# A graph layer on eight cores: the first branch of tiles 3 to 6 multiplied in full fp32, and the rounding of tiles 1, 2, 7 and 8 shared by three engines

## The chip, the cores and the metric

The kernel runs on all 8 NeuronCores of one Trainium2 chip. Each core computes 512 of the 4096 rows of the output and exchanges nothing with the others. The time is the device time in microseconds (us) of the slowest core. Five engines work side by side in a core: TensorE (PE) multiplies, VectorE (DVE), ScalarE (ACT) and GpSimd (POOL) do elementwise work, and SyncE (SP) issues the transfers (DMAs). PEld is TensorE's weight load, which overlaps its products.

## The reference, cut to what matters

```python
def _cxin_conv(x, a, eps, W, b):           # two branches: x1 = x, x2; the same matrix a = adj
    ax = a @ x                             # 4096x4096 by 4096x128, fp32
    h = ax + (1.0 + eps[0]) * ax
    for i in range(3):
        h = relu(h @ W[i].T + b[i])
    return h
out1 = _cxin_conv(x,  adj, eps1, W1, b1)
out2 = _cxin_conv(x2, adj, eps2, W2, b2)
y = layernorm(x + concatenate((out1, out2), axis=1) @ Wm.T + bm)
```

Nearly all of the work is the two products `adj @ x1` and `adj @ x2`, and nearly all of the bytes are `adj`: a core reads its own 512 rows of it, 8 MB.

## The kernel before, in words

A core's part of `adj` is laid out transposed, in 32 tiles of 128 nodes. One tile row holds 128 columns of x1, 128 of x2 and 512 of `adj`. The first 20 tiles (`FULL`) come whole, 128x768 or 384 KB each. The last 12 come in two blocks each: x1, x2 and the first 256 columns of `adj`, and later the other 256 columns. So there are 44 transfers, all issued by SP in order into `raw`, a ring of 10 buffers. The first 10 are issued at once. Each later one waits until the tile 10 places earlier has been used: by PE for tile 0, by DVE (`lo_ready`) for all others.

**Products.** PE multiplies at its fast rate in the type fp32r. To keep the accuracy of fp32 each operand is split into a rounded part `hi` and a rest `lo = raw - hi`, and each tile and branch takes three products: hi by hi, lo of x by hi of `adj`, hi of x by lo of `adj`. In the rows they read `ps_ax<-hi`, `ps_ax<-hi,lo` and `ps_ax<-lo,hi`, in that order, with two of each (one for a branch). Line 477 issues them all. Tile 0 alone is multiplied in full fp32 straight from `raw` (line 549), which needs no split; the trace shows two records for each of its two products.

**Who splits.** For tiles 1 to 7 (`X_ON_DVE` = 8 is the first that differs) DVE rounds the 256 columns of x (line 332), POOL rounds the first 128 columns of `adj` (line 197) and ACT the other 384 (line 227). From tile 8 on ACT does all rounding, x in line 225 and `adj` in line 227. DVE makes both rests, of x in line 338 and of `adj` in line 345. POOL also copies the core's own rows of x out of tiles 0 to 3 (line 205), and when the small parameters have landed it adds a bias to them, `x_res` in line 211.

**Order.** Every engine's order is written out by hand. PE takes the tiles one after the other: for tile t it waits for `hi`, multiplies twice, waits for the rest of x, multiplies twice, waits for the rest of `adj` and multiplies twice. Ahead of tile 0 it runs 7 bf16 products on constants (`WARM`, line 544), whose result is not used. After the 20 full tiles come the 12 first halves (`ps_half`), then the 12 second halves with the layers of the finished half between them, and an end of small products and the layer norm.

Of the kernel before, what the change touches and what calls it, by code (L numbers as in the profile page):

```python
# [9 lines left out]
def graph_layer_kernel(nc, full, first, second, params, out):  # L10
# [5 lines left out]
    F32, F32R, BF16 = mybir.dt.float32, mybir.dt.float32r, mybir.dt.bfloat16  # L16
# [6 lines left out]
    D = (full.shape[2] - W) // 2  # L23
    CT, HT = W // P, HW // P
    BLOCK = 2 * D + W
    LAYERS = (params.shape[1] - 3 * D - 2) // (2 * D + 2)
    RAW, SPLIT = 10, 20
    EPS = 1e-5
    WARM = 7
    X_ON_DVE, POOL_COLS = 8, 128  # L30


    SMALL_AT, LAYERS_AT, MERGE_AT = 10, (TILES + 3, TILES + 5), TILES + 8
# [12 lines left out]
    X0, A0, H2 = 0, 2 * D, 2 * D + HW  # L46

    ctx = ExitStack()
    with ctx:
        def sb(name, shape, dt=F32):  # L50
            return ctx.enter_context(nc.sbuf_tensor(name, shape, dt))

        def pb(name):
            return ctx.enter_context(nc.psum_tensor(name, [P, W], F32))

        def sem(name):
            return ctx.enter_context(nc.semaphore(name))

        raw = sb("raw", [P, RAW, BLOCK])
        hi = sb("hi", [P, SPLIT, BLOCK], F32R)  # L60
        lo = sb("lo", [P, SPLIT, BLOCK], F32R)
# [33 lines left out]
        ps_ax = [pb(f"ps_ax{b}") for b in range(2)]  # L95
# [6 lines left out]
        raw_landed = [sem(f"raw_landed{s}") for s in range(RAW)]  # L102
# [10 lines left out]
        first_x_hi_ready = sem("first_x_hi_ready")  # L113
        first_cols_ready = sem("first_cols_ready")
# [5 lines left out]
        hi_ready = sem("hi_ready")  # L120
        lo_ready = sem("lo_ready")
        tile_used = sem("tile_used")
        part_ready = sem("part_ready")
        half_done = [sem(f"half_done{b}") for b in range(2)]
        ax_done = [sem(f"ax_done{b}") for b in range(2)]
# [17 lines left out]
        def block_cols(i):  # L143

            return slice(0, BLOCK) if i < FULL else slice(0, H2) if i < TILES else slice(H2, BLOCK)

        def block_slot(i):

            return (i if i < TILES else i - REST) % SPLIT

        def adj_cols(i):

            cols = block_cols(i)
            return slice(max(cols.start, A0), cols.stop)
# [4 lines left out]
        @block.sync  # L159
        def _(sp):  # L160
            for i in range(BLOCKS):
                if i == SMALL_AT:
                    sp.dma_start(par[:, small:], params[:, small:]).then_inc(small_landed, 16)
                for b in range(2):
                    if i == LAYERS_AT[b]:
                        cols = branch_cols(b)
                        sp.dma_start(par[:, cols], params[:, cols]).then_inc(layers_landed[b], 16)
                if i == MERGE_AT:
                    sp.dma_start(par[:, w_cols:small], params[:, w_cols:small]).then_inc(merge_landed, 16)
                if i == RAW:  # L170

                    sp.wait_ge(tile_used, 1)
                elif i > RAW:

                    sp.wait_ge(lo_ready, i - RAW)
                if RAW <= i < RAW + CT:

                    sp.wait_ge(x_own_taken, i - RAW + 1)
                source = full[i] if i < FULL else first[i - FULL] if i < TILES else second[i - TILES]
                sp.dma_start(raw[:, i % RAW, block_cols(i)], source).then_inc(raw_landed[i % RAW], 16)  # L180


            sp.wait_ge(y_out_ready, HT)
            sp.dma_start(out[:, 0:HT, :], y_out[:, 0:HT, :]).then_inc(first_stored, 16)
            for t in range(HT):
                sp.wait_ge(end_out_ready[t], 1)
            sp.dma_start(out[:, HT:, :], y_out[:, HT:, :]).then_inc(stored, 16)
            sp.wait_ge(first_stored, 16)
            sp.wait_ge(stored, 16)


        @block.gpsimd
        def _(pool):
            def split_hi(i):

                pool.wait_ge(raw_landed[i], 16)
                nc.gpsimd.tensor_copy(hi[:, i, A0:A0 + POOL_COLS],  # L197
                                      raw[:, i, A0:A0 + POOL_COLS]).then_inc(first_cols_ready, 1)

            for t in range(CT):  # L200

                if t > 0:
                    split_hi(t)
                pool.wait_ge(raw_landed[t], 16)
                nc.gpsimd.tensor_copy(x_own[:, t, :], raw[:, t, X0:X0 + D]).then_inc(x_own_taken, 1)
            for i in range(CT, X_ON_DVE):
                split_hi(i)

            pool.wait_ge(small_landed, 16)
            pool.wait_ge(x_own_taken, CT)  # L210
            nc.gpsimd.tensor_tensor(x_res[:], x_own[:], bm[:, None, :].broadcast_to([P, CT, D]),
                                    ALU.add).then_inc(x_res_ready, 1)
# [3 lines left out]
        def _(act):  # L216
            def split_hi(i):

                act.wait_ge(raw_landed[i % RAW], (i // RAW + 1) * 16)
                if SPLIT <= i < TILES:  # L220

                    act.wait_ge(tile_used, i - SPLIT + 1)
                r, s = i % RAW, block_slot(i)
                if X_ON_DVE <= i < TILES:
                    nc.scalar.activation(hi[:, s, X0:A0], raw[:, r, X0:A0], ACT.Copy).then_inc(x_hi_ready, 1)  # L225
                cols = adj_cols(i) if i >= X_ON_DVE else slice(A0 + POOL_COLS, BLOCK)
                nc.scalar.activation(hi[:, s, cols], raw[:, r, cols], ACT.Copy).then_inc(hi_ready, 1)  # L227

            def relu(half, b, l):
# [35 lines left out]
            for i in range(1, PART_AT):  # L265
                split_hi(i)
# [6 lines left out]
            for i in range(PART_AT, TILES + 3):  # L273
                split_hi(i)
            round_weights(0)
            for i in range(TILES + 3, TILES + 5):
                split_hi(i)
# [47 lines left out]
        def _(dve):  # L325
            def split_lo(i):

                r, s = i % RAW, block_slot(i)
                if i < X_ON_DVE:

                    dve.wait_ge(raw_landed[r], 16)
                    nc.vector.tensor_copy(hi[:, s, X0:A0], raw[:, r, X0:A0]).then_inc(first_x_hi_ready, 1)  # L332
                    dve.wait_ge(first_x_hi_ready, i)
                if i < TILES:
                    if i >= X_ON_DVE:

                        dve.wait_ge(x_hi_ready, i - X_ON_DVE + 1)
                    nc.vector.tensor_tensor(lo[:, s, X0:A0], raw[:, r, X0:A0], hi[:, s, X0:A0].bitcast(F32),  # L338
                                            ALU.subtract).then_inc(x_lo_ready, 1)

                dve.wait_ge(hi_ready, i)
                if i < X_ON_DVE:
                    dve.wait_ge(first_cols_ready, i)
                cols = adj_cols(i)
                nc.vector.tensor_tensor(lo[:, s, cols], raw[:, r, cols], hi[:, s, cols].bitcast(F32),  # L345
                                        ALU.subtract).then_inc(lo_ready, 1)
# [78 lines left out]
            for i in range(1, EPS_AT):  # L425
                split_lo(i)
# [3 lines left out]
            for i in range(EPS_AT, TILES + 3):  # L430
                split_lo(i)
            weights_low(0)
            split_lo(TILES + 3)
            dve.wait_ge(two_eps_ready, 1)
            scale_half(0)
# [37 lines left out]
        def _(pe):  # L473
            def product(dst, x_part, adj_part, b, t, cols, start=False, stop=False, reopened=False):

                s, x = t % SPLIT, slice(X0 + b * D, X0 + (b + 1) * D)
                return nc.tensor.matmul(dst, x_part[:, s, x], adj_part[:, s, cols], start=start, stop=stop,  # L477
                                        skip_group_check=reopened)
# [63 lines left out]

            for _ in range(WARM):
                nc.tensor.matmul(ps_z[0][:], warm[:, 0:P], warm, start=True, stop=True)  # L544
# [3 lines left out]
            for b in range(2):  # L548
                last = nc.tensor.matmul(ps_ax[b][:], raw[:, 0, X0 + b * D:X0 + (b + 1) * D], raw[:, 0, A0:],  # L549
                                        start=True, stop=False)  # L550
            last.then_inc(tile_used, 1)

            for t in range(1, FULL):

                if t < X_ON_DVE:
                    pe.wait_ge(first_x_hi_ready, t)
                    pe.wait_ge(first_cols_ready, t)

                for x_part, adj_part, ready in ((hi, hi, hi_ready), (lo, hi, x_lo_ready), (hi, lo, lo_ready)):
                    pe.wait_ge(ready, t)  # L560
                    for b in range(2):
                        last = product(ps_ax[b][:], x_part, adj_part, b, t, slice(A0, BLOCK),
                                       stop=t == FULL - 1 and adj_part is lo)
                last.then_inc(tile_used, 1)
# [27 lines left out]
            for t in range(HT):  # L592
                pe.wait_ge(end_h_ready[t], LAYERS + 1)
                nc.tensor.matmul(ps_m_end[t][:, 0:D], h[1][:, 1, t * P:(t + 1) * P], wm_cen[:, 1, :],
                                 start=False, stop=True).then_inc(end_m_done[t], 1)
# [44 lines left out]
```

## Time and profile before

Three runs took 65.12 us in the median (65.06 to 65.79). The profiled execution took 65.58 us, which is 1.78 us more than its span of 63.8 us; a span runs from a core's first instruction to its last.

| | profiled execution |
|---|---|
| time | 65.58 us |
| span of the slowest core (core 5) | 63.8 us |
| spans of the other cores | 62.6 to 63.8 us |
| PE busy | 56.4 us, 88% |
| DVE busy | 46.6 us, 73% |
| ACT busy | 39.9 us, 62% |
| POOL busy | 6.1 us, 10% |

A row of a timeline shows the start, the length, the engine with its line, the operation with what it writes and reads, and in square brackets how long the engine had been idle and what ended that. Consecutive equal instructions are merged; "x2" is then two of them. As PE's products overlap in the records, the time of one product is read from the distance between starts, not from the length.

### The profile page before, as it was taken

What the parts mean: (1) busy time and instruction counts of PE and PEld (TensorE: products, weight loads), DVE (VectorE), ACT (ScalarE), POOL (GpSimd) and SP (SyncE); (2) the same over time, 40 slices, a digit from 0 to 9 for tenths busy, and PEclk for the clock granted to TensorE, in tenths of its full rate; (3) what the DMA queues carried; (4) which work ended last, traced back from release to release, by engine and by line L of the source; (5) the groups of instructions that cost most, each with busy time, mean ns of one, the idle gap of its engine ahead of it and who ended that gap; (6) DMA issues with size and microseconds to landing.
All of it is one profiled execution on the core that took longest, in us unless ns stands there. A gap on an engine that the chain in (4) does not pass through costs nothing.

```text
span 63.8 us, 1019 instructions; the slowest of 8 cores (62.6 to 63.8 us)
## 1 busy us (share of the span) xinstructions
PE 56.4 (88%) x321; PEld 46.3 (73%) x321; DVE 46.6 (73%) x130; ACT 39.9 (62%) x102; POOL 6.1 (10%) x16
## 2 busy tenths in 40 slices
PE   5949598978998999999999999999999999999500
PEld 1312455647885888888888999999999999989300
DVE  0000887949999999789799996988895939746840
ACT  5300333324779188679669989883998863677740
POOL 1010555223162000000000000000000000000000
PEclk9999999999999999999999999999999999999999
DMA  0598999999999999999999899898700000000022
GB/s 0 141 314 218 293 295 256 266 335 347 328 361 368 329 287 291 340 311 277 358 371 334 256 250 313 257 337 229 222 0 10 0 0 0 0 0 0 0 82 82
DMA packets 7204, 13.49 MB, mean 212 GB/s; under 512 B 800, under 2 KB 3104, under 8 KB 7200
## 3 DMA queue, kind: packets, MB, share of 16 engines
q1 hardware_dynamic: 7200, 13.44, 69.0%
q8 instruction: 2, 0.03, 0.2%
q14 instruction: 2, 0.02, 0.1%
HBM read 13.18 MB, written 0.26 MB: 211 GB/s over the span
## 4 chain that ended last, share of the span: by engine, by line
PE 62%; DMA 17%; DVE 11%; SPq 3%; issue 2%
PE ps_ax L477 38%; DMA raw<-in_full 17%; PE ps_half L477 14%; DVE lo L345 6%; SPq L180 3%; PE ps_z L518 2%; PE ps_m L530 1%; DVE hi L332 1%; PE ps_z L539 1%; PE ps_z L508 1%; PE ps_z L510 1%; PE ps_z L509 1%; PE ps_half L539 1%; DVE lo L338 1%; DVE y L378 1%
## 5 line engine op out<-in xcount | busy, mean ns | idle before, releaser
L227 ACT ACTIVATE hi<-raw 128x256 fp32r<-128x256 f32 (+2 forms) x43 | 20.3, 484 | 10.9 <-DMA raw<-in_full 10.5
L345 DVE TENSOR_TENSOR lo<-raw,hi 128x256 fp32r<-128x256 f32 (+1 forms) x43 | 24.2, 571 | 0.6
L477 PE MATMUL ps_ax<-hi 128*128 128x512 f32 (+1 forms) x62 | 19.1, 358 | 1.6 <-ACT hi L227 1.6
L477 PE MATMUL ps_ax<-lo,hi 128*128 128x512 f32 (+1 forms) x62 | 18.7, 351 | 0.2 <-DVE lo L345 0.2
L477 PE MATMUL ps_ax<-hi,lo 128*128 128x512 f32 (+1 forms) x62 | 18.5, 349 | 0.0
L477 PEld LDWEIGHTS ps_ax<-hi 128*128 128x128 f32 x62 | 11.3, 189 | 5.1 <-DVE hi L332 4.0
L338 DVE TENSOR_TENSOR lo<-raw,hi 128x256 fp32r<-128x256 f32 x31 | 13.0, 421 | 1.6 <-ACT hi L225 1.1
L477 PEld LDWEIGHTS ps_ax<-lo,hi 128*128 128x128 f32 x62 | 11.6, 189 | 2.2 <-DVE lo L345 0.6
L225 ACT ACTIVATE hi<-raw 128x256 fp32r<-128x256 f32 x24 | 9.9, 414 | 4.8 <-DMA raw<-in_full 4.0
L477 PEld LDWEIGHTS ps_ax<-hi,lo 128*128 128x128 f32 x62 | 11.7, 189 | 1.6
L332 DVE CAST hi<-raw 128x256 fp32r<-128x256 f32 x7 | 2.1, 304 | 7.4 <-DMA raw<-in_full 7.3
L477 PE MATMUL ps_half<-lo,hi 128*128 128x256 f32 x24 | 6.8, 283 | 0.0
L477 PE MATMUL ps_half<-hi,lo 128*128 128x256 f32 x24 | 6.8, 283 | 0.0
L477 PE MATMUL ps_half<-hi 128*128 128x256 f32 x24 | 6.8, 283 | 0.0
L232 ACT ACTIVATE h_half<-ps_z,par 128x256 f32<-128x256 f32 x9 | 4.1, 470 | 2.2 <-PE ps_z L518 1.4
L477 PEld LDWEIGHTS ps_half<-hi 128*128 128x128 f32 x24 | 4.6, 192 | 0.0
L477 PEld LDWEIGHTS ps_half<-hi,lo 128*128 128x128 f32 x24 | 4.6, 192 | 0.0
L477 PEld LDWEIGHTS ps_half<-lo,hi 128*128 128x128 f32 x24 | 4.6, 192 | 0.0
L360 DVE TENSOR_TENSOR h_lo<-h_half,h_hi 128x256 fp32r<-128x256 f32 x6 | 2.5, 424 | 1.9 <-ACT h_hi L235 1.6
L544 PE MATMUL ps_z<-const-bfloat16-1.0 128*128 128x512 bf16 x7 | 3.0, 602 | 0.8 <-PEq L633 0.8
L197 POOL CAST hi<-raw 128x128 fp32r<-128x128 f32 x7 | 2.8, 405 | 7.1 <-DMA raw<-in_full 7.1
L549 PE MATMUL ps_ax<-raw 128*128 128x512 f32 x4 | 2.0, 619 | 0.8 <-DMA raw<-in_full 0.8
(60 smaller groups left out, 46.3 us busy)
## 6 DMA issues: line engine op xcount, KB each, us to landing
raw<-in_full SPq DMA_DIRECT2D x20, 384.0 KB, 10.8
raw<-in_first SPq DMA_DIRECT2D x12, 256.0 KB, 7.4
raw<-in_second SPq DMA_DIRECT2D x12, 128.0 KB, 5.0
par<-in_params SPq DMA_DIRECT2D x2, 192.0 KB, 5.7
out<-y_out SPq DMA_DIRECT2D x2, 128.0 KB, 1.8
par<-in_params SPq DMA_DIRECT2D x1, 128.0 KB, 4.5
par<-in_params SPq DMA_DIRECT2D x1, 68.0 KB, 11.3
```

Source lines behind the costliest of these rows:

```text
L180: sp.dma_start(raw[:, i % RAW, block_cols(i)], source).then_inc(raw_landed[i % RAW], 16)
L197: nc.gpsimd.tensor_copy(hi[:, i, A0:A0 + POOL_COLS], raw[:, i, A0:A0 + POOL_COLS]).then_inc(first_cols_ready, 1)
L225: nc.scalar.activation(hi[:, s, X0:A0], raw[:, r, X0:A0], ACT.Copy).then_inc(x_hi_ready, 1)
L227: nc.scalar.activation(hi[:, s, cols], raw[:, r, cols], ACT.Copy).then_inc(hi_ready, 1)
L232: nc.scalar.activation(h[half][:, b, :], ps_z[b][:, 0:HW], ACT.Relu, bias=bias(b, l)).then_inc(h_ready[half][b], 1)
L332: nc.vector.tensor_copy(hi[:, s, X0:A0], raw[:, r, X0:A0]).then_inc(first_x_hi_ready, 1)
L338: nc.vector.tensor_tensor(lo[:, s, X0:A0], raw[:, r, X0:A0], hi[:, s, X0:A0].bitcast(F32), ALU.subtract).then_inc(x_lo_ready, 1)
L345: nc.vector.tensor_tensor(lo[:, s, cols], raw[:, r, cols], hi[:, s, cols].bitcast(F32), ALU.subtract).then_inc(lo_ready, 1)
L360: nc.vector.tensor_tensor(h_lo[:, b, :], h[0][:, b, :], h_hi[:, b, :].bitcast(F32), ALU.subtract).then_inc(h_lo_ready[b], 1)
L477: return nc.tensor.matmul(dst, x_part[:, s, x], adj_part[:, s, cols], start=start, stop=stop, skip_group_check=reopened)
L544: nc.tensor.matmul(ps_z[0][:], warm[:, 0:P], warm, start=True, stop=True)
L549: last = nc.tensor.matmul(ps_ax[b][:], raw[:, 0, X0 + b * D:X0 + (b + 1) * D], raw[:, 0, A0:], start=True, stop=False)
```

## The change

- In tiles 3 to 6 (`PLAIN_TILES`) branch 1 is multiplied in full fp32 from `raw`, as in tile 0, as soon as the tile has landed and ahead of the tile's other products. Branch 2 keeps its three products. DVE rounds and subtracts only x2 (128 columns) there.
- SP waits for that fp32 product as well (`raw_used`) before it refills the buffer of such a tile.
- POOL rounds its 128 columns of `adj` in tiles 1, 2, 7 and 8 (`POOL_TILES`) alone; in tiles 3 to 6 ACT rounds all 512.
- DVE rounds x up to tile 8 instead of tile 7.
- 8 products on constants instead of 7.

```diff
-    WARM = 7
-    X_ON_DVE, POOL_COLS = 8, 128
+    WARM = 8
+    X_ON_DVE, PLAIN_TILES, POOL_TILES, POOL_COLS = 9, (3, 4, 5, 6), (1, 2, 7, 8), 128
...
+                if i - RAW in PLAIN_TILES:
+                    sp.wait_ge(raw_used, PLAIN_TILES.index(i - RAW) + 1)
...
-                cols = adj_cols(i) if i >= X_ON_DVE else slice(A0 + POOL_COLS, BLOCK)
+                cols = slice(A0 + POOL_COLS, BLOCK) if i in POOL_TILES else adj_cols(i)
...
+                x = slice(X0 + D if i in PLAIN_TILES else X0, A0)
...
-                    nc.vector.tensor_copy(hi[:, s, X0:A0], raw[:, r, X0:A0]).then_inc(first_x_hi_ready, 1)
+                    nc.vector.tensor_copy(hi[:, s, x], raw[:, r, x]).then_inc(first_x_hi_ready, 1)
...
+                if t in PLAIN_TILES:
+                    pe.wait_ge(raw_landed[t], 16)
+                    nc.tensor.matmul(ps_ax[0][:], raw[:, t, X0:X0 + D], raw[:, t, A0:],
+                                     start=False, stop=False).then_inc(raw_used, 1)
...
-                    for b in range(2):
+                    for b in range(1 if t in PLAIN_TILES else 0, 2):
```

On PE, this is tile 3 before: six products, the first of them behind the rounding of POOL, ACT and DVE. `ps_ax0` belongs to branch 1, `ps_ax1` to branch 2.

```order
L477 MATMUL ps_ax0<-hi 128x512 [waits hi_ready,first_cols_ready,first_x_hi_ready]
L477 MATMUL ps_ax1<-hi 128x512
L477 MATMUL ps_ax0<-hi,lo 128x512 [waits x_lo_ready]
L477 MATMUL ps_ax1<-hi,lo 128x512
L477 MATMUL ps_ax0<-lo,hi 128x512 [waits lo_ready]
L477 MATMUL ps_ax1<-lo,hi 128x512
```

And these are tiles 3 and 4 of the change:

```order
L567 MATMUL ps_ax0<-raw 128x512 [waits raw_landed3]
L486 MATMUL ps_ax1<-hi 128x512 [waits hi_ready,first_x_hi_ready]
L486 MATMUL ps_ax1<-hi,lo 128x512 [waits x_lo_ready]
L486 MATMUL ps_ax1<-lo,hi 128x512 [waits lo_ready]
L567 MATMUL ps_ax0<-raw 128x512 [waits raw_landed4]
L486 MATMUL ps_ax1<-hi 128x512 [waits hi_ready,first_x_hi_ready]
L486 MATMUL ps_ax1<-hi,lo 128x512 [waits x_lo_ready]
L486 MATMUL ps_ax1<-lo,hi 128x512 [waits lo_ready]
```

The first product of such a tile now waits for the landing alone; three fp32r products of branch 1 became one fp32 product.

On DVE, these are tiles 2 and 3 of the change, the rounding of x, its rest and the rest of `adj` for each:

```order
L341 CAST hi<-raw 128x256 [waits raw_landed2]
L347 TENSOR_TENSOR lo<-raw,hi 128x256 [waits first_x_hi_ready]
L354 TENSOR_TENSOR lo<-raw,hi 128x512 [waits first_cols_ready,hi_ready]
L341 CAST hi<-raw 128x128 [waits raw_landed3]
L347 TENSOR_TENSOR lo<-raw,hi 128x128 [waits first_x_hi_ready]
L354 TENSOR_TENSOR lo<-raw,hi 128x512 [waits hi_ready]
```

Before, every tile from 1 to 7 read as tile 2 does here. In tiles 3 to 6 the first two instructions are half as wide, and the third no longer waits for POOL (`first_cols_ready`).

## Rows read from the trace of the kernel before

**Rows 1.** The page: busy time of each engine, share of the span, instructions

```profile
PE 56.4 (88%) x321; PEld 46.3 (73%) x321; DVE 46.6 (73%) x130; ACT 39.9 (62%) x102; POOL 6.1 (10%) x16
```

**Rows 2.** The cores: span of each, and mean granted clock of TensorE

```profile
core 4: 63.8 us, clock 0.987
core 5: 63.8 us, clock 1.000
...
core 7: 63.4 us, clock 1.000
```

**Rows 3.** The chain that ended last, core 5: start, length, what

```profile
18.36 1.73 DVE lo L345
...
20.12 15.71 PE ps_ax L477 x68
```

**Rows 4.** Timeline of core 5, PE, from 0 to 21 us

```profile
0.78 2.98 PE L544 MATMUL ps_z<-const-bfloat16-1.0 128*128 128x512 bf16 x7 [0.78 <-PEq L633]
4.57 1.99 PE L549 MATMUL ps_ax<-raw 128*128 128x512 f32 x4 [0.81 <-DMA raw<-in_full]
...
14.61 0.70 PE L477 MATMUL ps_ax<-hi 128*128 128x512 f32 x2 [0.63 <-ACT hi L227]
...
18.84 0.62 PE L477 MATMUL ps_ax<-hi 128*128 128x512 f32 x2
...
20.12 0.73 PE L477 MATMUL ps_ax<-lo,hi 128*128 128x512 f32 x2 [0.21 <-DVE lo L345]
20.69 0.62 PE L477 MATMUL ps_ax<-hi 128*128 128x512 f32 x2
```

**Rows 5.** Timeline of core 5, weight loads of tile 0's fp32 products

```profile
5.11 0.19 PEld L549 LDWEIGHTS ps_ax<-raw 128*128 128x128 f32 x1 [0.24 <-issue]
5.54 0.19 PEld L549 LDWEIGHTS ps_ax<-raw 128*128 128x128 f32 x1 [0.24 <-issue]
```

**Rows 6.** Timeline of core 5, ACT, tiles 5 to 8

```profile
13.94 0.52 ACT L227 ACTIVATE hi<-raw 128x384 fp32r<-128x384 f32 x1 [1.73 <-DMA raw<-in_full]
14.94 0.53 ACT L227 ACTIVATE hi<-raw 128x384 fp32r<-128x384 f32 x1 [0.48 <-DMA raw<-in_full]
...
16.81 0.42 ACT L225 ACTIVATE hi<-raw 128x256 fp32r<-128x256 f32 x1 [0.40 <-DMA raw<-in_full]
17.14 0.61 ACT L227 ACTIVATE hi<-raw 128x512 fp32r<-128x512 f32 x1
```

**Rows 7.** Timeline of core 5, DVE, tiles 7 and 8

```profile
16.68 0.28 DVE L332 CAST hi<-raw 128x256 fp32r<-128x256 f32 x1
...
17.34 0.68 DVE L345 TENSOR_TENSOR lo<-raw,hi 128x512 fp32r<-128x512 f32 x1
17.94 0.42 DVE L338 TENSOR_TENSOR lo<-raw,hi 128x256 fp32r<-128x256 f32 x1
18.27 1.79 DVE L345 TENSOR_TENSOR lo<-raw,hi 128x512 fp32r<-128x512 f32 x1
```

**Rows 8.** Timeline of core 5, POOL

```profile
18.10 1.42 POOL L211 TENSOR_TENSOR x_res<-x_own,par 128x512 f32<-128x512 f32 x1 [1.88 <-DMA par<-in_params]
```

**Rows 9.** Timeline of core 4, PE, DVE and POOL around tiles 4 and 8

```profile
13.26 0.70 PE L477 MATMUL ps_ax<-hi 128*128 128x512 f32 x2 [0.24 <-ACT hi L227]
...
20.69 0.63 PE L477 MATMUL ps_ax<-hi 128*128 128x512 f32 x2
...
17.94 1.52 DVE L338 TENSOR_TENSOR lo<-raw,hi 128x256 fp32r<-128x256 f32 x1
...
17.88 1.30 POOL L211 TENSOR_TENSOR x_res<-x_own,par 128x512 f32<-128x512 f32 x1 [1.66 <-DMA par<-in_params]
```

**Rows 10.** Timeline of core 7, PE

```profile
4.59 3.78 PE L549 MATMUL ps_ax<-raw 128*128 128x512 f32 x4 [0.67 <-DMA raw<-in_full]
7.38 1.84 PE L477 MATMUL ps_ax<-hi 128*128 128x512 f32 x2
...
40.87 0.38 PE L477 MATMUL ps_half<-hi 128*128 128x256 f32 x1 [0.30 <-DVE lo L345]
```

More of the change, by code:

```diff
@@ L122, in graph_layer_kernel @@
         tile_used = sem("tile_used")
+        raw_used = sem("raw_used")
         part_ready = sem("part_ready")
@@ L200, in _ @@
             for t in range(CT):
-                if t > 0:
+                if t in POOL_TILES:
                     split_hi(t)
@@ L206, in _ @@
             for i in range(CT, X_ON_DVE):
-                split_hi(i)
+                if i in POOL_TILES:
+                    split_hi(i)
             pool.wait_ge(small_landed, 16)
@@ L337, in split_lo @@
                         dve.wait_ge(x_hi_ready, i - X_ON_DVE + 1)
-                    nc.vector.tensor_tensor(lo[:, s, X0:A0], raw[:, r, X0:A0], hi[:, s, X0:A0].bitcast(F32),
+                    nc.vector.tensor_tensor(lo[:, s, x], raw[:, r, x], hi[:, s, x].bitcast(F32),
                                             ALU.subtract).then_inc(x_lo_ready, 1)
                 dve.wait_ge(hi_ready, i)
-                if i < X_ON_DVE:
-                    dve.wait_ge(first_cols_ready, i)
+                if i in POOL_TILES:
+                    dve.wait_ge(first_cols_ready, POOL_TILES.index(i) + 1)
                 cols = adj_cols(i)
@@ L553, in _ @@
             for t in range(1, FULL):
+                if t in PLAIN_TILES:
+                    pe.wait_ge(raw_landed[t], 16)
+                    nc.tensor.matmul(ps_ax[0][:], raw[:, t, X0:X0 + D], raw[:, t, A0:],
+                                     start=False, stop=False).then_inc(raw_used, 1)
                 if t < X_ON_DVE:
                     pe.wait_ge(first_x_hi_ready, t)
-                    pe.wait_ge(first_cols_ready, t)
+                if t in POOL_TILES:
+                    pe.wait_ge(first_cols_ready, POOL_TILES.index(t) + 1)
                 for x_part, adj_part, ready in ((hi, hi, hi_ready), (lo, hi, x_lo_ready), (hi, lo, lo_ready)):
                     pe.wait_ge(ready, t)
-                    for b in range(2):
+                    for b in range(1 if t in PLAIN_TILES else 0, 2):
                         last = product(ps_ax[b][:], x_part, adj_part, b, t, slice(A0, BLOCK),
```

## The prediction

> **What bounds the kernel now.** I read the page first, then the cores, the chain of waits, and the timelines of PE, DVE, ACT and POOL up to 21 us. PE is busy 88% of the span, DVE 73%, ACT 62% [rows 1]. The reader is to see that this share hides two regimes. Cores 4 and 5 set the time with 63.8 us each, core 7 follows with 63.4 [rows 2]. On core 5 the chain runs through PE from 20.12 us on, with 15.71 us for 68 products, and just before that through one DVE instruction of line 345 [rows 3]. So from 20.12 us to the end the order of PE's own products sets the time. Before that PE stands idle several times: it waits for landings and for the rounding behind them [rows 4]. Whatever the change brings must make PE start tile 9 earlier than at 20.69 us, the last row there. What comes after is untouched.
>
> Why 20.69? POOL computes x_res from 18.10 to 19.52 us, as soon as its parameters have landed [rows 8]. The DVE instruction that starts behind it, the rest of `adj` of tile 8, takes 1.79 us instead of the 0.68 us of the same instruction one tile earlier [rows 7]. It ends at 20.06, and PE's third pair of products of tile 8 starts at 20.12 [rows 4]. Without that wait it would have started at 18.84 + 4 x 0.23 = 19.76. On core 4 POOL runs from 17.88 to 19.18 us, DVE's rest of x of tile 8 takes 1.52 us, and PE starts tile 9 at 20.69 as well [rows 9].
>
> **The change part by part.** The sum is made for core 5 in the profiled execution (65.58 us, which is 0.46 us above the median of 65.12).
>
> *PE, products.* 15.71 us for 68 gives 0.231 us for an fp32r product of 512 columns [rows 3], so branch 1 of a tile costs 3 x 0.231 = 0.69 us. A full fp32 product consists of two halves with 0.43 us from one to the next [rows 5], so 0.86 us. Each of the tiles 3 to 6 adds 0.17 us of PE work, 0.68 us in all. Where PE is idle anyway, this is hidden. Where it isn't, it is paid in full.
>
> *PE, waits.* Tile 5 had landed at 13.92, since ACT began it at 13.94 [rows 6], but PE began at 14.61 after 0.63 us of idle time [rows 4]. Now its fp32 product starts at 13.95 and ends at 14.81. The rounded 512 columns are ready by 13.94 + 0.65 = 14.59, so the three products of branch 2 follow without a wait, to 15.50. Tile 6 takes 0.86 + 0.69 = 1.55 us, to 17.05. Tile 7 takes six products, 1.39 us, to 18.44 instead of 18.84 [rows 4]. That is 0.40 us earlier: 0.66 us from the start, less 0.17 us for each of tiles 5 and 6, is 0.32; the other 0.08 are small pauses of PE that the rows contain (4.23 us for three tiles from 14.61 to 18.84) and my count does not.
>
> *DVE.* An instruction of line 345 with 512 columns takes 0.60 us from start to start (17.34 to 17.94), one of line 338 with 256 takes 0.33 (17.94 to 18.27) [rows 7], so 128 columns are worth 0.13 us. The rounding and the rest of x together take 0.66 us for 256 columns each (16.68 to 17.34) [rows 7]. In tiles 3 to 6 both are half as wide, which saves between 0.13 us (if the rounding has a fixed price) and 0.33 us (if neither has). I take 0.26, as the slope of the two rows gives it. Tile 8 gains an instruction: its rounding of x comes from ACT to DVE and costs 0.33 us. So on core 5, tile 5's last instruction waits for ACT and starts at 14.60; tile 6's at 15.60, again behind ACT (14.94 + 0.65 [rows 6]); then tile 7 from 16.20 to 17.46, and tile 8's rounding and rest of x to 18.12. The rest of `adj` of tile 8 would start at 18.12 to 18.2, against 18.27 before.
>
> *x_res against DVE.* Nothing in the change moves the landing that releases POOL. POOL has rounded tile 8 well before (landed by 16.81, when ACT took it [rows 6]). x_res starts at 18.10 again [rows 8], so DVE's instruction at 18.12 or later is caught again. If being caught costs the 1.11 us that it cost before (1.79 less 0.68 [rows 7]), it ends 0.07 to 0.15 us earlier than 20.06. The row also fits a block that ends with POOL's instruction: 19.52 plus 0.54 us is 20.06 [rows 7, 8]. Then the end stays where it is.
> The Trainium skill (SBUF — State Buffer, Summary: rules for kernel authors) states this second form: with two SBUF inputs on DVE against a GpSimd instruction that reads SBUF, the second to issue "fully blocks until the first finishes". By that rule the change gains nothing on this core, by the fixed surcharge it gains 0.07 to 0.15 us; the trace's 1.79 us agrees with both.
>
> PE reaches the third pair of tile 8 at 18.44 + 0.92 = 19.36 us, and waits there for 0.7 us instead of 0.37. **Its gain of 0.40 us is given back.** Saving on core 5: 0 to 0.15 us. On core 4 the caught instruction becomes the next one on DVE, the rest of `adj`, since DVE is earlier by some 0.3 us; it ends at 19.18 + 0.54 = 19.72 instead of about 20.05, and the core gains up to 0.3 us [rows 9]. Core 5 then sets the time alone.
>
> *ACT.* In tiles 3 to 6 it rounds 512 columns, 0.61 us instead of 0.52 [rows 6]. PE covers these 0.09 us with the fp32 product, and DVE with its half-width x work down to the waits counted above. In tile 8 ACT drops the 256 columns of x and does 384 of `adj`, 0.5 us less than 1.0, at a place where it runs ahead.
>
> *POOL.* Four roundings fall away and one is added. The chance of small DVE collisions falls; none is on the chain.
>
> *Warm-up.* Seven products run from 0.78 to 3.76, 0.43 us apart, which is the lower level of the clock, 1.2 GHz. An eighth ends at 4.19, before tile 0 is taken at 4.57 [rows 4]. On a core whose tile 0 lands earlier it delays tile 0 by at most 0.43 us, ahead of idle time of PE. Price 0 to 0.43 us; I take 0, nearest to core 5's row.
>
> *New waits.* SP's wait for the fp32 product stands behind its wait for `lo_ready` of the same tile. On core 5 that product ends at 14.81, the rest at 15.2, so SP's queue (tiles 13 to 16 and all behind them) is not held up. PE's wait for the landing comes before all other waits of the tile, and holds up nothing that could have run.
>
> **Sum.** 65.58 - 0.1 = 65.5 us in this execution, and so 65.0 us for the median.
>
> **The rivals.**
> *A. DVE slips past x_res.* I put DVE's decisive start at 18.12 to 18.2 against 18.10. If it saves 0.1 us more, the instruction goes first and ends at 18.8. PE is not stopped in tile 8, and starts tile 9 at 18.44 + 1.39 = 19.83: 0.86 us less on core 5. But core 7 then stands at 63.4 us or more, so the kernel gains 0.4 to 0.8 us: 64.3 to 64.7, say 64.5. For it: the small margin. Against it: this has to happen on each of the late cores.
> *B. A core without idle time pays.* Core 7 ran at the lower clock until about 9.0 us (3.78 us for tile 0, 1.84 us for the first pair of tile 1), and from 4.59 to 40.87 us PE shows no idle time [rows 10]. There the 0.68 us are paid, and 0.30 come back at 40.87, where it waited for late data: 63.4 + 0.38 = 63.8 us, level with core 5. If the landings of such a core are also a little later, or the 0.30 us do not come back, the kernel is slower: +0.3 to +0.7, 65.4 to 65.8. It decides from the point where the fully busy core is less than 0.68 us ahead of the slowest. Against it: the eighth warm-up product shortens the 0.67 us of idle time ahead of tile 0 that this core had.
> *C. The fp32 products run at half rate.* At 1.2 GHz each costs 1.72 us instead of 0.86. If PE's clock fell in these tiles, up to 4 x 0.86 = 3.4 us would be added where nothing hides them: 66.5 to 68.5. Core 5's tile 0 speaks against it: its last halves ran at the higher level.
> That the change doesn't do what it says can't be: the order shows one fp32 product in the place of three.
>
> **How the numbers follow.** Forecast (nothing, 64.8 to 65.3): 0.55. A: 0.22. B: 0.18. C: 0.05. The likeliest gives 65.0 us. The range reaches over A and B, 64.3 to 65.8, and leaves C and the ends of A and B out. About 2% (1.3 us) is what a measurement of this kernel can tell from no change. Faster by more would need all 0.86 us and more on every late core: 0.02. Slower by more is C: 0.04. Within 2%: 0.94.
>
> **What would show it.** In the timeline of the slowest core: fp32 products about 0.86 us each, starting with the landing, in tiles 3 to 6; PE at tile 8 some 0.4 us earlier; a DVE instruction of 1.4 to 1.9 us beside x_res; PE waiting for it in tile 8, longer than 0.21 us of idle; tile 9 at 20.5 to 20.7 us. I am wrong if the long DVE instruction belongs to tile 9 or PE passes it without waiting (A), if the slowest core shows no idle time of PE from tile 1 on (B), or if the fp32 halves stand 0.85 us apart (C).

## The result

The changed kernel is slower: 65.77 us in the median of 12 runs (65.25 to 66.72), against 65.12 us for the kernel before in the same session. The ratio of the two is 1.0083, with a 95% interval of 1.0058 to 1.0109, so about 0.5 us. This is under the 2% that I called measurable, and yet clear of the noise. The forecast was 65.0 us, slightly faster: 65.77 us lies inside its range of 64.3 to 65.8 us, and the time moved the other way. Some executions of any of these kernels fall into a second, slower state; the ratios leave them out and the medians don't, so the two can differ by 0.2 us.

The profiled execution took 65.45 us, with a span of 63.6 us. It happens to be a quick one and about as long as the profiled execution of before (65.58 us). So the two traces can't be compared by their length. They are compared by place.

The page and the cores of the changed kernel:

```profile
span 63.6 us, 1011 instructions; the slowest of 8 cores (62.6 to 63.6 us)
...
PE 58.1 (91%) x318; PEld 45.9 (72%) x318; DVE 45.5 (72%) x131; ACT 39.6 (62%) x101; POOL 4.9 (8%) x13
```

```profile
core 3: 63.4 us, clock 0.994
...
core 7: 63.6 us, clock 1.000
```

PE is busy 1.7 us longer than in [rows 1], DVE 1.1 us less. The slowest core is now core 7. Its chain of waits:

```profile
3.68 11.22 DMA raw<-in_full
14.93 0.64 ACT hi L235
...
18.32 1.80 DVE lo L354
20.16 15.71 PE ps_ax L486 x68
```

The reader sees the picture of [rows 3] again. PE's own order starts at 20.16 us here and at 20.12 before, and right ahead of it stands the same DVE instruction. The PE timeline of core 7, from tile 3 on:

```profile
10.20 1.12 PE L567 MATMUL ps_ax<-raw 128*128 128x512 f32 x2
...
11.92 1.02 PE L567 MATMUL ps_ax<-raw 128*128 128x512 f32 x2
...
13.47 1.02 PE L567 MATMUL ps_ax<-raw 128*128 128x512 f32 x2
13.93 0.79 PE L486 MATMUL ps_ax<-hi 128*128 128x512 f32 x1
...
15.03 1.04 PE L567 MATMUL ps_ax<-raw 128*128 128x512 f32 x2
...
16.67 0.70 PE L486 MATMUL ps_ax<-hi 128*128 128x512 f32 x2
...
18.36 0.62 PE L486 MATMUL ps_ax<-hi 128*128 128x512 f32 x2
18.82 0.62 PE L486 MATMUL ps_ax<-hi,lo 128*128 128x512 f32 x2
20.16 0.73 PE L486 MATMUL ps_ax<-lo,hi 128*128 128x512 f32 x2 [0.71 <-DVE lo L354]
20.73 0.62 PE L486 MATMUL ps_ax<-hi 128*128 128x512 f32 x2
```

The tiles 4, 5 and 6 start 1.55 us apart, as 0.86 + 0.69 said. Tile 8 starts at 18.36, before tile 8 of [rows 4] on core 5 (18.84), but PE then stands idle for 0.71 us instead of 0.21 and takes tile 9 at 20.73.

The same can be read core by core, from the starts of tiles 7 and 9. In the mean of the eight cores tile 7 starts at 16.63 us, against 16.89 before, and tile 9 at 19.89, against 19.87: the gain is given back. But not by the cores of before. Cores 4 and 5, at 20.69 us before, now start tile 9 at 19.90 and 19.34. Cores 3 and 7, undisturbed at 19.32 and 19.64 before, now start it at 20.46 and 20.73. Tile 9 on core 3, before and after:

```profile
19.32 0.61 PE L477 MATMUL ps_ax<-hi 128*128 128x512 f32 x2
...
19.90 0.72 PE L486 MATMUL ps_ax<-lo,hi 128*128 128x512 f32 x2 [0.82 <-DVE lo L354]
20.46 0.63 PE L486 MATMUL ps_ax<-hi 128*128 128x512 f32 x2
```

DVE and POOL of core 7 in the changed kernel show what PE waits for:

```profile
14.93 0.23 DVE L341 CAST hi<-raw 128x128 fp32r<-128x128 f32 x1 [0.60 <-DMA raw<-in_full]
15.19 0.29 DVE L347 TENSOR_TENSOR lo<-raw,hi 128x128 fp32r<-128x128 f32 x1
15.59 0.69 DVE L354 TENSOR_TENSOR lo<-raw,hi 128x512 fp32r<-128x512 f32 x1
16.20 0.38 DVE L341 CAST hi<-raw 128x256 fp32r<-128x256 f32 x1
...
16.96 0.78 DVE L354 TENSOR_TENSOR lo<-raw,hi 128x512 fp32r<-128x512 f32 x1
17.66 0.28 DVE L341 CAST hi<-raw 128x256 fp32r<-128x256 f32 x1
17.98 0.42 DVE L347 TENSOR_TENSOR lo<-raw,hi 128x256 fp32r<-128x256 f32 x1
18.32 1.79 DVE L354 TENSOR_TENSOR lo<-raw,hi 128x512 fp32r<-128x512 f32 x1
```

```profile
15.95 0.48 POOL L203 CAST hi<-raw 128x128 fp32r<-128x128 f32 x1 [5.39 <-DMA raw<-in_full]
16.89 0.30 POOL L203 CAST hi<-raw 128x128 fp32r<-128x128 f32 x1 [0.46 <-DMA raw<-in_full]
18.07 1.49 POOL L219 TENSOR_TENSOR x_res<-x_own,par 128x512 f32<-128x512 f32 x1 [0.87 <-DMA par<-in_params]
```

The instruction at 17.66 is the one that the change adds in tile 8. Without it the rest of `adj` would have started at about 18.00 (18.32 less the 0.32 us from 17.66 to 17.98), just ahead of POOL's x_res at 18.07. With it, it starts at 18.32 and takes 1.79 us.

For all experiments below I read one more number from PE's timelines: the distance from the start of tile 7 to the start of tile 9, as a mean of the eight cores of the profiled execution. Two undisturbed tiles take 2.72 us (12 products of 0.227 us; no core of any run is more than 0.01 us below it). Before the change the mean is 2.98 us, after it 3.26. On core 7 of the changed kernel it is 4.06 us: of the 1.34 us beyond 2.72, 1.01 us are lost in tile 8 and 0.33 us already in tile 7, where the rests also come late.

### The profile page after: what moved, and what is told of

It is laid out like the page before. It is cut to its first block, busy times and chain, and to the rows that moved or that the text cites. A ratio compares the mean times of both kernels' runs of the same rounds, so it can differ in the third digit from the quotient of the medians.

```text
span 63.6 us, 1011 instructions; the slowest of 8 cores (62.6 to 63.6 us)
## 1 busy us (share of the span) xinstructions
PE 58.1 (91%) x318; PEld 45.9 (72%) x318; DVE 45.5 (72%) x131; ACT 39.6 (62%) x101; POOL 4.9 (8%) x13
## 4 chain that ended last, share of the span: by engine, by line
PE 62%; DMA 18%; DVE 9%; SPq 4%; issue 2%; ACT 1%
PE ps_ax L486 38%; DMA raw<-in_full 18%; PE ps_half L486 14%; DVE lo L354 5%; SPq L186 4%; PE ps_z L527 2%; PE ps_m L539 1%; PE ps_z L548 1%; PE ps_z L517 1%; PE ps_z L519 1%; PE ps_z L518 1%; PE ps_half L548 1%; ACT hi L235 1%; DVE y L387 1%; DVE hi L341 1%
## 5 line engine op out<-in xcount | busy, mean ns | idle before, releaser
L354 DVE TENSOR_TENSOR lo<-raw,hi 128x256 fp32r<-128x256 f32 (+1 forms) x43 | 23.9, 568 | 0.6
L486 PE MATMUL ps_ax<-lo,hi 128*128 128x512 f32 (+1 forms) x58 | 18.0, 352 | 0.7 <-DVE lo L354 0.7
L486 PE MATMUL ps_ax<-hi,lo 128*128 128x512 f32 (+1 forms) x58 | 17.6, 346 | 0.0
L347 DVE TENSOR_TENSOR lo<-raw,hi 128x256 fp32r<-128x256 f32 (+1 forms) x31 | 12.5, 402 | 2.7 <-ACT hi L233 2.4
L486 PEld LDWEIGHTS ps_ax<-hi 128*128 128x128 f32 x58 | 10.7, 189 | 3.9 <-DVE hi L341 1.5
L486 PEld LDWEIGHTS ps_ax<-lo,hi 128*128 128x128 f32 x58 | 10.8, 189 | 3.2 <-DVE lo L354 2.0
L486 PEld LDWEIGHTS ps_ax<-hi,lo 128*128 128x128 f32 x58 | 10.9, 189 | 1.9 <-issue 0.5
L341 DVE CAST hi<-raw 128x256 fp32r<-128x256 f32 (+1 forms) x8 | 2.2, 269 | 7.3 <-DMA raw<-in_full 7.3
L553 PE MATMUL ps_z<-const-bfloat16-1.0 128*128 128x512 bf16 x8 | 3.6, 628 | 0.8 <-PEq L647 0.8
L567 PE MATMUL ps_ax<-raw 128*128 128x512 f32 x8 | 4.2, 608 | 0.0
L553 PEld LDWEIGHTS ps_z<-const-bfloat16-1.0 128*128 128x128 bf16 x8 | 1.0, 140 | 2.4 <-issue 2.4
```

The source lines that it names most:

```text
L341: nc.vector.tensor_copy(hi[:, s, x], raw[:, r, x]).then_inc(first_x_hi_ready, 1)
L347: nc.vector.tensor_tensor(lo[:, s, x], raw[:, r, x], hi[:, s, x].bitcast(F32), ALU.subtract).then_inc(x_lo_ready, 1)
L567: nc.tensor.matmul(ps_ax[0][:], raw[:, t, X0:X0 + D], raw[:, t, A0:], start=False, stop=False).then_inc(raw_used, 1)
```

## The experiments

Two theories stood against each other. **Theory P**: the added PE work of the fp32 products (0.68 us) is paid. **Theory X**: DVE's added rounding in tile 8 pushes the rest of `adj` of tile 8 under x_res. Ratios are against the kernel before in the same session, with 95% intervals. They are to be compared, not the times: the experiments were measured in three further sessions, in which the kernel before took 65.69, 65.11 and 65.02 us. To the first belong the products alone, all but the products and the two late kernels; to the second the changed kernel again, the one with the rounding back and the two middle ones; to the third the added rounding alone and the kernels with x_res on DVE. Traces of different sessions differ too: in the first, DVE reached the rest of `adj` of tile 19 at 32.2 us or later in the mean of the cores, in the others at 31.1 to 31.9 us.

| kernel | x of tile 8 by | fp32 products | x_res | ratio to before | tile 7 to 9, us |
|---|---|---|---|---|---|
| before | ACT | no | POOL, 18 us | 1 | 2.98 |
| changed | DVE | yes | POOL, 18 us | 1.0083 (1.0058 to 1.0109) | 3.26 |
| changed, again | DVE | yes | POOL, 18 us | 1.0058 (1.0022 to 1.0094) | 3.42 |
| fp32 products alone | ACT | yes | POOL, 18 us | 1.0001 (0.9962 to 1.0039) | 2.76 |
| all but the products | DVE | no | POOL, 18 us | 1.0023 (0.9986 to 1.0060) | 3.29 |
| added rounding alone | DVE | no | POOL, 18 us | 1.0060 (1.0037 to 1.0083) | 3.21 |
| changed, rounding back | ACT | yes | POOL, 18 us | 0.9974 (0.9942 to 1.0006) | 2.88 |
| before, x_res late | ACT | no | POOL, 33 us | 1.0101 (1.0056 to 1.0145) | 2.74 |
| changed, x_res late | DVE | yes | POOL, 33 us | 1.0066 (1.0030 to 1.0102) | 2.82 |
| before, x_res middle | ACT | no | POOL, 25 us | 0.9961 (0.9928 to 0.9993) | 2.73 |
| changed, x_res middle | DVE | yes | POOL, 25 us | 0.9993 (0.9954 to 1.0032) | 2.80 |
| before, x_res on DVE | ACT | no | DVE, 52 us | 0.9985 (0.9955 to 1.0016) | 2.74 |
| changed, x_res on DVE | DVE | yes | DVE, 52 us | 0.9973 (0.9945 to 1.0001) | 2.74 |
| same, rounding back | ACT | yes | DVE, 52 us | 0.9979 (0.9948 to 1.0009) | 2.77 |

### The fp32 products alone

The diffs are against the changed kernel, except those of x_res, which go into either kernel.

```diff
-    WARM = 8
+    WARM = 7
-    X_ON_DVE, PLAIN_TILES, POOL_TILES, POOL_COLS = 9, (3, 4, 5, 6), (1, 2, 7, 8), 128
+    X_ON_DVE, PLAIN_TILES, POOL_TILES, POOL_COLS = 8, (3, 4, 5, 6), (1, 2, 3, 4, 5, 6, 7), 128
```

> The kernel before with one part of the change: branch 1 of tiles 3 to 6 in full fp32. Who rounds what stays as before (DVE rounds x up to tile 7, POOL 128 columns in tiles 1 to 7), and 7 warm-up products. Theory P (products: the 0.68 us of added PE work are paid, since PE has little idle time left at tiles 4 to 6): +0.3 to +0.7 us against before. Theory X (x_res: DVE's instruction blocked by POOL's x_res now falls on tile 8 and later, because the change gives DVE an extra rounding in tile 8): this kernel lacks that rounding, so -0.2 to +0.2 us.

With the products go DVE's half-width x work in tiles 3 to 6 and the wait of SP. Measured: 65.77 us, ratio 1.0001 (0.9962 to 1.0039). No cost and no gain that these runs show. Theory P asked for +0.3 us or more; the upper end of the interval is +0.26 us. PE starts tile 7 at 17.18 us in the mean of the cores and tile 9 2.76 us later, so here nothing is given back in tile 8.

### All but the products

```diff
-    X_ON_DVE, PLAIN_TILES, POOL_TILES, POOL_COLS = 9, (3, 4, 5, 6), (1, 2, 7, 8), 128
+    X_ON_DVE, PLAIN_TILES, POOL_TILES, POOL_COLS = 9, (), (1, 2, 7, 8), 128
```

> The change without its fp32 products: all tiles take three fp32r products per branch; DVE rounds x up to tile 8, POOL rounds in tiles 1, 2, 7 and 8 alone, 8 warm-up products. Theory P: no PE work is added, so -0.1 to +0.1 us against before. Theory X: DVE has the full x work in tiles 3 to 6 and an extra rounding in tile 8, so it comes to tile 8's rest of adj 0.3 us later and is caught there on more cores: +0.2 to +0.6 us.

Measured: 65.94 us, ratio 1.0023 (0.9986 to 1.0060), which is -0.1 to +0.4 us. This is inconclusive: the interval reaches into the ranges of both theories, though the distance from tile 7 to 9 grew to 3.29 us, as Theory X has it.

### x_res held back to 33 us, in both kernels

```diff
+            pool.wait_ge(lo_ready, FULL - 1)
             pool.wait_ge(small_landed, 16)
```

> The changed kernel, with POOL's x_res held back until DVE has finished the rests of tile 19 (about 32 us), where PE is behind DVE. Theory X: the block of 1.1 us leaves tiles 8 and 9; PE loses nothing there, 0.6 us of the mean core and over 1 us of the slowest come back: 64.8 us or less, 0.3 us or more below before. Theory P: PE pays for its products all the same; x_res is worth what it is worth in the kernel before, 0.3 us: 65.4 to 65.6 us, above before.

> The kernel before with x_res held back in the same way. Its trace shows PE held up at tile 8 by 0.45 us on five of the eight cores, both of the slowest among them. Theory X: -0.3 to -0.5 us against before, and not faster than the changed kernel with x_res held back. Theory P: the same -0.3 to -0.5 us, and 0.4 to 0.7 us faster than the changed kernel with x_res held back.

Measured: the changed kernel 66.34 us, ratio 1.0066 (1.0030 to 1.0102), the kernel before 66.37 us, ratio 1.0101 (1.0056 to 1.0145). By the ratios that is +0.4 and +0.7 us. Theory X's expectation for the changed kernel, and the expectation of both theories for the kernel before, missed in sign. The +0.4 us alone would fit Theory P, but its other half did not come: the changed kernel was to stay 0.4 us or more above the kernel before, and isn't above it. (In the trace of before PE is held up on four cores, 2, 4, 5 and 6, by 0.5 us each, and not on five.) The block left tiles 8 and 9 as meant (2.82 and 2.74 us), and did more harm where it went. This is core 0 of the kernel before with x_res late, in the timelines of POOL, DVE and PE:

```profile
33.49 1.49 POOL L212 TENSOR_TENSOR x_res<-x_own,par 128x512 f32<-128x512 f32 x1 [16.73 <-DVE lo L346]
...
33.73 1.53 DVE L346 TENSOR_TENSOR lo<-raw,hi 128x256 fp32r<-128x256 f32 x1
...
49.88 0.39 PE L509 MATMUL ps_z<-h_hi,w_hi 128*128 128x256 f32 x1 [0.57 <-DVE h_lo L361]
```

and its chain of waits after the block:

```profile
42.31 0.38 DVE lo L346 x2
42.69 5.45 DMA raw<-in_second
48.16 0.42 ACT hi L228
48.57 0.36 ACT h_half L233
...
49.40 0.44 DVE h_lo L361
49.88 0.39 PE ps_z L509
```

DVE's rests free the buffers that SP refills. Stopped for 1.1 us at 33 us, DVE works without a pause until 42.7, where it frees the buffer of one of the last blocks. That block lands 5.45 us later. ACT does its rounding in order ahead of the layer's relu, and so PE waits in the layers. The last landing of a core came at 48.4 us in the mean, against 46.4 in the trace of before. Not all of these 2 us are the block's: in the two traces of the same session without it (the products alone, all but the products) the last input transfers end at about 47.1 and 47.3 us, some 1 us ahead of the late kernels. So by the traces a delay of about 1 us in the refills reaches the end of the kernel. The supply of data is a second bound close behind PE, which the forecast had treated as far away.

### The changed kernel again, and with the rounding back on ACT

```diff
-    X_ON_DVE, PLAIN_TILES, POOL_TILES, POOL_COLS = 9, (3, 4, 5, 6), (1, 2, 7, 8), 128
+    X_ON_DVE, PLAIN_TILES, POOL_TILES, POOL_COLS = 8, (3, 4, 5, 6), (1, 2, 7, 8), 128
...
-            for i in range(CT, X_ON_DVE):
+            for i in range(CT, POOL_TILES[-1] + 1):
```

> The changed kernel once more, unaltered, so that its distance from the kernel before is measured in the same call as its variants (its parts came out at 0 and +0.2 us in a call in which the kernel before itself took 65.7 us). Theory X (DVE's extra rounding in tile 8 puts the rest of adj of tile 8 under x_res on nearly every core): +0.3 to +0.6 us against before. Theory P (the added PE work is paid): +0.3 to +0.7 us. If the two parts simply add up: +0.1 to +0.2 us.

> The changed kernel with the rounding of x of tile 8 back on ACT, as in the kernel before; the fp32 products, POOL's tiles and the 8 warm-up products stay. Theory X: DVE starts the rest of adj of tile 8 0.33 us earlier, ahead of x_res on several cores; 0.2 to 0.5 us faster than the changed kernel, level with before. Theory P: no difference from the changed kernel, +0.3 us or more against before.

Measured, in one session: the changed kernel 65.61 us, ratio 1.0058 (1.0022 to 1.0094); with the rounding of one tile back on ACT 65.04 us, ratio 0.9974 (0.9942 to 1.0006). One instruction of 0.3 us, moved from DVE to ACT, is worth some 0.5 us of the whole. And the second kernel is the whole change but for this instruction, with the fp32 products, POOL's tiles, SP's wait and the eighth warm-up product: none of them leaves a cost that the runs show. The rest of tile 8's `adj` is blocked on seven of eight cores in the first and on one in the second. On the other seven of the second the block falls on the next instruction, the rest of x of tile 9. Core 0 of the second, DVE:

```profile
18.53 0.68 DVE L354 TENSOR_TENSOR lo<-raw,hi 128x512 fp32r<-128x512 f32 x1
19.14 1.52 DVE L347 TENSOR_TENSOR lo<-raw,hi 128x256 fp32r<-128x256 f32 x1
```

and its POOL:

```profile
18.57 1.80 POOL L219 TENSOR_TENSOR x_res<-x_own,par 128x512 f32<-128x512 f32 x1 [0.84 <-DMA par<-in_params]
```

Tile 8's rest of `adj` started 0.04 us ahead of x_res and was not lengthened (0.68 us). Tile 9's rest of x took 1.52 us, in a tile where PE had not arrived yet.

### The added rounding alone

```diff
-    WARM = 8
+    WARM = 7
-    X_ON_DVE, PLAIN_TILES, POOL_TILES, POOL_COLS = 9, (3, 4, 5, 6), (1, 2, 7, 8), 128
+    X_ON_DVE, PLAIN_TILES, POOL_TILES, POOL_COLS = 9, (), (1, 2, 3, 4, 5, 6, 7), 128
...
-            for i in range(CT, X_ON_DVE):
+            for i in range(CT, POOL_TILES[-1] + 1):
```

> The kernel before with one thing changed: the rounding of x of tile 8 moves from ACT to DVE (0.33 us on DVE, ahead of the rest of adj of tile 8). No fp32 product, POOL's tiles 1 to 7 and 7 warm-up products as before. Theory X: DVE comes to tile 8's rest of adj 0.33 us later and is caught there by x_res on more cores: +0.2 to +0.5 us against before. If the extra rounding costs only together with the fp32 products: 0 to +0.1 us.

Measured: 65.47 us, ratio 1.0060 (1.0037 to 1.0083). The kernel before with this one instruction moved loses 0.4 us, within the intervals all that the whole change loses. In its trace five cores are caught in tile 8: two in the rest of `adj` (cores 1 and 5), three one instruction earlier, in the rest of x (cores 2, 4 and 7). Its slowest core, core 5, in DVE, POOL and PE:

```profile
17.38 0.29 DVE L341 CAST hi<-raw 128x256 fp32r<-128x256 f32 x1
17.70 0.43 DVE L347 TENSOR_TENSOR lo<-raw,hi 128x256 fp32r<-128x256 f32 x1
18.04 1.79 DVE L354 TENSOR_TENSOR lo<-raw,hi 128x512 fp32r<-128x512 f32 x1
...
17.92 1.36 POOL L219 TENSOR_TENSOR x_res<-x_own,par 128x512 f32<-128x512 f32 x1 [1.66 <-DMA par<-in_params]
...
18.26 0.62 PE L486 MATMUL ps_ax<-hi 128*128 128x512 f32 x2
...
19.89 0.73 PE L486 MATMUL ps_ax<-lo,hi 128*128 128x512 f32 x2 [0.56 <-DVE lo L354]
20.45 0.63 PE L486 MATMUL ps_ax<-hi 128*128 128x512 f32 x2
```

Without the rounding at 17.38 the rest of `adj` would start near 17.7, before x_res at 17.92, and PE would have gone on at 19.17 (18.26 + 4 x 0.227) instead of 19.89.

### x_res held back to 25 us, in both kernels

```diff
+            pool.wait_ge(lo_ready, 13)
             pool.wait_ge(small_landed, 16)
```

> The changed kernel with x_res held back until DVE has finished tile 13 (about 25 us). Held back to 33 us it freed tiles 8 and 9 but stopped DVE where SP's refills have little in the queue, and the last landings came 1 to 2 us later. At 25 us the queue still holds transfers of several us and PE is some 1.5 us behind DVE. Theory X with this supply limit: 0.4 to 0.8 us faster than the changed kernel. Theory P: at most 0.3 us faster.

> The kernel before with x_res held back to about 25 us in the same way. Theory X: 0.2 to 0.4 us faster than before, since PE lost 0.45 us at tile 8 on five of eight cores; and no faster than the changed kernel with x_res held back. Theory P: the same gain, but the changed kernel with x_res held back stays 0.4 us or more above this one. If the supply of data bounds both: no difference from before.

Measured: the changed kernel 64.94 us, ratio 0.9993 (0.9954 to 1.0032), which is some 0.4 us better than the changed kernel by the ratios; the kernel before 65.03 us, ratio 0.9961 (0.9928 to 0.9993). So most of the loss is the collision in tiles 8 and 9, and the place of x_res costs the kernel before a little too, by its interval between 0.05 and 0.5 us. Both gains lie at the low end of what Theory X asked for, and the changed kernel stays 0.2 us above the kernel before by the ratios, half of what Theory P asked for at least; their intervals overlap.

### x_res on DVE at the centring

```diff
-            pool.wait_ge(small_landed, 16)
-            pool.wait_ge(x_own_taken, CT)
-            nc.gpsimd.tensor_tensor(x_res[:], x_own[:], bm[:, None, :].broadcast_to([P, CT, D]),
-                                    ALU.add).then_inc(x_res_ready, 1)
...
             def centre():
+                dve.wait_ge(small_landed, 16)
+                dve.wait_ge(x_own_taken, CT)
+                nc.vector.tensor_tensor(x_res[:], x_own[:], bm[:, None, :].broadcast_to([P, CT, D]),
+                                        ALU.add).then_inc(x_res_ready, 1)
```

> The kernel before with x_res computed by DVE at the start of the centring, at about 53 us, where DVE was idle 1.2 us later on, instead of by POOL at 18 us. DVE is never blocked by it. Theory X: PE's 0.45 us at tile 8 on five of eight cores are gone: -0.3 to -0.4 us against before, as with x_res held back to 25 us (-0.2 us) or a little better. If x_res matters only through the cores' spread: -0.1 us or nothing.

> The changed kernel with x_res computed by DVE at about 53 us in the same way. Theory X: all that the change loses is the collision, so this is 0.5 to 0.8 us faster than the changed kernel and within 0.2 us of the kernel before with x_res on DVE. Theory P: the fp32 products cost 0.3 us or more even without the collision, so it stays that much above the kernel before with x_res on DVE.

> The changed kernel with the rounding of x of tile 8 back on ACT and x_res on DVE at about 53 us. Without x_res in the way the 0.33 us of DVE in tile 8 should matter little: Theory X: level with the changed kernel with x_res on DVE alone, within 0.15 us, and the fastest or level with the fastest of all: -0.3 to -0.6 us against before.

Measured: 64.82, 64.80 and 64.85 us, ratios 0.9985 (0.9955 to 1.0016), 0.9973 (0.9945 to 1.0001) and 0.9979 (0.9948 to 1.0009). Without the collision neither the fp32 products nor the added rounding make a difference that these runs show, and the changed kernel is no longer slower than the kernel before. Against its own ratios of 1.0083 and 1.0058 it gained 0.5 to 0.7 us, as Theory X asked. The expected gains over the kernel before (-0.3 to -0.4 us for the first, -0.3 to -0.6 us for the last) were too bold: the medians are 0.2 us below before, and each interval reaches 1 or past it. The slowest core of the changed kernel with x_res on DVE (core 1), in DVE and PE, shows what comes next:

```profile
52.39 0.69 DVE L407 TENSOR_TENSOR x_res<-x_own,par 128x512 f32<-128x512 f32 x1
...
46.09 0.36 PE L517 MATMUL ps_z<-h_hi,w_hi 128*128 128x256 f32 x1 [0.76 <-DVE h_lo L365]
```

and its chain of waits:

```profile
36.78 6.89 DMA raw<-in_second
43.70 0.43 ACT hi L231
```

x_res takes 0.69 us where DVE has time. But a core that comes early to the layers now waits there for h, which hangs on a landing 6.89 us after its issue.

## Why the prediction was wrong, point by point

- **PE's products: right.** The fp32 product was put at 0.86 us and a tile at 1.55; tiles 4, 5 and 6 start 1.55 us apart. The added work did not lengthen the kernel: 1.0001 for the products alone. Rival B (it is paid) named the right direction, and a time that fits 65.77 us, by a mechanism that the runs don't support.
- **PE reaches tile 8 earlier and waits there longer: right, though on another core.** Core 7 has 0.71 us of idle time, where 0.21 stood on core 5 before, and in the mean of the cores tile 8 starts at 18.05 us instead of 18.26. "The gain is given back" was the right half of the reasoning.
- **"Core 5 then sets the time alone", with a saving of 0 to 0.15 us: this step failed.** I worked the sum out for one core, which was one of four already caught in tile 8 before (cores 2, 4, 5 and 6), and counted the added rounding of 0.33 us as paid by DVE's savings. I did not ask what it does to the four that had escaped, where the block fell on the rest of x of tile 9. The runs show its price: +0.4 us when it is added alone (1.0060), 0.5 us back when it alone is taken away (1.0058 to 0.9974). In the trace of after five cores are caught in the rest of `adj` of tile 8, in the repeated run seven; core 5, which was to set the time, slips past in the first. The caught cores also lose more: from tile 7 to 9 they take 3.5 us in the mean in the changed kernel's two traces, against 3.2 before. It is not mainly an effect of taking the slowest of eight: with the added rounding alone the mean span of the cores grew by 0.37 us and the slowest core's by 0.38, in the repeat of the changed kernel by 0.25 and 0.39.
- **The savings on DVE: mis-sized.** The sum took 0.26 us per plain tile off DVE and set it against the added 0.33 us. A half-width rounding takes 0.26 us to the next start (14.93 to 15.19) instead of the assumed 0.20. More important, the saving is not there to be had. On core 7 tile 6 landed just before 14.93, DVE did its short work, and then waited for ACT's 512 columns until 15.59, which is 0.66 us after the landing, exactly the time of the full-width work (0.66 us by [rows 7]). So the savings went into a wait, and the cost stood in tile 8, where DVE was late. I had seen both waits for ACT on core 5 and drew no conclusion for the rest. Nor did tile 7 cost DVE the forecast 1.26 us. On core 7 it takes 1.46 (16.20 to 17.66): POOL's roundings of tiles 7 and 8 run beside two of its instructions, which take 0.38 and 0.78 us where [rows 7] have 0.28 and 0.68. The forecast had put these collisions at nothing ("none is on the chain"); here they are 0.20 us of DVE's delay.
- **The block ends with POOL's instruction: half right.** See the last section. The blocked instruction does end a fixed time after POOL's, but POOL's end is not pinned: it moves with DVE's own instructions, so where DVE works without a pause each 0.1 us that it is late is 0.1 us that PE waits longer. The forecast took the end as pinned at 19.52 us in its second form.
- **The new waits: wrong as a step, without a cost that shows.** "SP's queue is not held up", said the forecast. SP's own waits in the changed kernel name the fp32 product, on every core; this is core 7:

```profile
SPq L181 <- PE ps_ax L567: 3.4, 3, 1.2
```

  Only the part beyond DVE's rest is new. On core 7 the rest of tile 4 ends at 12.69 us, the fp32 product at 12.94, and the refill is issued at 13.02. Over the cores and tiles of this trace the product comes after the rest more often than not, mostly by less than 0.6 us. With the wait in place and the added rounding gone the ratio is 0.9974, so no loss from it shows in the time.
- **Warm-up, POOL's fewer roundings in tiles 3 to 6:** costed at nothing, and nothing shows. The eighth warm-up product was not tried by itself.
- **Rival A** (DVE slips past x_res) came true on cores 0, 1 and 5 of the changed kernel. Its condition, that it happens on every late core, was not met. **Rival C** did not occur: at 1.55 us for a tile the fp32 product takes 0.86 us, not 1.72.

That the added rounding alone costs what the change costs, and that it costs nothing once x_res is elsewhere, is shown by the runs. Why the fp32 products gain nothing is open. In the trace of the changed kernel the idle time that they fill is given back in tile 8; in the trace of the products alone it is not, and the time is level all the same. The later refills behind SP's new wait are one candidate, and no run separates it.

## What to carry to other kernels

When the time is that of the slowest of several cores, a step has to be worked out for the cores that are just clear of a collision, not only for the one that is already in it. A saving on an engine counts only where that engine is not waiting for another; an added instruction counts where it is late, so the two don't cancel because their sum is zero. And before an instruction is moved onto DVE, look at what POOL starts in the next microsecond.

## What the runs showed of the hardware

I had not expected how regular the block is. On three cores the blocked instruction of 512 columns takes 1.79 us. It starts 0.17 us after x_res on core 5 of before [rows 7, 8], 0.25 us after on core 7 of the changed kernel, and 0.12 us after on core 5 with the added rounding alone. POOL's instruction is 1.42, 1.49 and 1.36 us long in these. Each time it ends 1.24 or 1.25 us after the start of the blocked DVE instruction (19.52 - 18.27, 19.56 - 18.32, 19.28 - 18.04). With 256 columns it is the same: on core 0 of the changed kernel with the rounding back, x_res ends at 20.37, which is 1.23 us after 19.14, though it had started 0.57 us ahead. So POOL's instruction seems to make no headway until the DVE instruction that is running ends, and DVE's next one is then 1.1 us longer than alone.

The 1.1 us is not a fixed surcharge. With x_res at 25 us DVE pauses now and then, and an instruction of 256 columns that it starts 0.41 us after x_res takes 1.17 us (core 3 of the kernel before, x_res middle), one that it starts 0.91 us after x_res 0.67 us (core 5), against 0.42 alone. What holds in all 88 cores that have x_res on POOL, in eleven kernels, is the end: the first DVE instruction that starts after x_res ends 0.54 to 0.56 us after x_res does if it has 512 columns, and 0.27 to 0.30 us if it has 256. So the block ends with POOL's instruction, and POOL's end is set by the DVE instruction that was running when it was issued.

The Trainium skill (SBUF — State Buffer, Summary: rules for kernel authors) says that of a DVE instruction with two SBUF inputs and a GpSimd instruction that reads SBUF the second to issue "fully blocks until the first finishes". These traces agree if the rule is applied twice: x_res, issued while a DVE instruction runs, waits for that one's end, and DVE's next instruction then waits for x_res. In the forecast I had applied it once.
